# An attention and routed-FFN kernel moved from split products by 128 rows to plain fp32 products by batches of 256

**Profiler page.** One profiled execution on the slowest core, in us unless ns is written; L12 is line 12 of the kernel. 1 busy time (PEld: TensorE's weight loads), 2 busy tenths in 40 slices (PEclk: granted clock), 3 DMA queues, 4 the chain that ended last, 5 costly groups with the idle time before them and its releaser, 6 DMA issues.

```text
span 1327.4 us, 56976 instructions
## 1 busy us (share of the span) xinstructions
PE 1217.2 (92%) x22390; PEld 1017.8 (77%) x22391; DVE 1007.4 (76%) x2338; ACT 689.6 (52%) x1488; POOL 260.5 (20%) x251
## 2 busy tenths in 40 slices
PE   4689999999999999999999999999999749999996
PEld 3577788878888887888888878888887637788875
DVE  5777777777877777778777877777876547888885
ACT  2445544545555555455555555455554416666764
POOL 0400000000000000000000000000000137777775
PEclk9999999999999999999999999999999959999999
DMA  5012221121111121111121112111121014454442
GB/s 173 29 55 62 61 68 59 59 51 59 51 59 53 65 72 51 59 51 59 51 65 53 59 51 73 60 61 51 59 75 42 26 37 118 125 147 138 143 137 55
DMA packets 80452, 93.77 MB, mean 71 GB/s; under 512 B 21228, under 2 KB 64400, under 8 KB 80404
## 3 DMA queue, kind: packets, MB, share of 16 engines
q1 hardware_dynamic: 68004, 63.71, 15.4%
q0 software_dynamic: 12400, 29.42, 7.5%
HBM read 58.89 MB, written 36.29 MB: 72 GB/s over the span
## 4 chain that ended last, share of the span: by engine, by line
PE 34%; DVE 33%; issue 14%; POOL 6%; DMA 5%; ACT 5%; DVEq 1%; SPq 1%; POOLq 0%; ACTq 0%
PE bank L490 7%; PE bank L545 6%; PE bank L465 4%; POOL sb_arena L373 4%; PE bank L476 4%; PE bank L564 3%; DVE sb_hid_lo L1023 3%; PE bank L554 3%; DVE sb_arena L988 3%; DVE sb_arena L981 3%; DVE sb_arena L962 3%; DVE sb_rowmax L978 3%; ACT sb_arena L715 3%; PE bank L509 3%; DVE sb_z L990 3%
## 5 line engine op out<-in xcount | busy, mean ns | idle before, releaser
L761 ACT ACTIVATE sb_silu<-bank 128x256 f32<-128x256 f32 x256 | 98.2, 384 | 398.2 <-PE bank L545 397.1
L362 POOL DMA_INDIRECT slot_table<-sb_tokid,sb_slot x64 | 62.9, 982 | 953.7 <-DVE sb_hid L1018 875.6
L545 PE MATMUL bank<-sb_gu_hi_w,sb_y_hi 128*128 128x512 f32 x512 | 211.7, 413 | 5.6 <-POOL sb_down_lo L349 5.6
L545 PE MATMUL bank<-sb_gu_lo_w,sb_y_hi 128*128 128x512 f32 x512 | 204.0, 398 | 0.0
L545 PE MATMUL bank<-sb_gu_hi_w,sb_y_lo 128*128 128x512 f32 x512 | 203.4, 397 | 0.0
L564 PE MATMUL bank<-sb_down_hi,sb_hid_hi 128*128 128x256 f32 x512 | 169.6, 331 | 8.1 <-DVE sb_base L1088 6.0
L564 PE MATMUL bank<-sb_down_lo,sb_hid_hi 128*128 128x256 f32 x512 | 145.2, 284 | 0.0
L564 PE MATMUL bank<-sb_down_hi,sb_hid_lo 128*128 128x256 f32 x512 | 144.8, 283 | 0.0
L1023 DVE TENSOR_TENSOR sb_hid_lo<-bank,sb_hid_hi 128x256 fp32r<-128x256 f32 x256 | 106.9, 417 | 35.7 <-ACT sb_hid_hi L767 35.5
L1018 DVE TENSOR_TENSOR sb_hid<-bank,sb_silu 128x256 f32<-128x256 f32 x256 | 107.4, 420 | 33.5 <-ACT sb_silu L761 23.1
L554 PEld LDWEIGHTS bank<-sb_consts,sb_hid 128*128 128x128 f32 x512 | 64.3, 141 | 88.5 <-DVE sb_hid L1018 36.3
(11 more groups left out here) (139 smaller groups left out, 2620.8 us busy)
## 6 DMA issues: line engine op xcount, KB each, us to landing
sb_arena<-in_xT SPq DMA_DIRECT2D x32, 256.0 KB, 2.7
sb_base<-in_x SPq DMA_DIRECT2D x32, 256.0 KB, 3.4
sb_e_gu<-in_gate_up SPq DMA_DIRECT2D x16, 512.0 KB, 4.2
routed_rows<-sb_ys SPq DMA_DIRECT2D x32, 256.0 KB
y_rows<-sb_ys SPq DMA_DIRECT2D x32, 256.0 KB
routed_rows<-sb_base SPq DMA_DIRECT2D x32, 256.0 KB, 2.3
sb_e_down<-in_down SPq DMA_DIRECT2D x16, 256.0 KB, 3.6
sb_arena<-demod_rows SPq DMA_DIRECT2D x31, 128.0 KB, 3.3
```

Of the source, the lines that this page charges most:

```text
L362: pool.indirect_dma_start(slot_table[:, :], bass.IndirectOffsetOnAxis(slot[:, t:t + 1], 0), tokid[:, t:t + 1], None, bounds_check=TABLE - ...
L545: last = mm(ps_gu[g % 2][:, :], a[:, par, k, :], w[:, k, g, :], start=(k == 0 and n == 0), stop=(k == KT - 1 and n == 2))
L761: nc.scalar.activation(silu[:, g % 2, :], ps_gu[g % 2][:, 0:F], ACT.Silu)\
```

**Timings so far.**

| what | value |
|---|---|
| measured time, median of 3 (lowest, highest) | 1329.06 us (1326.43, 1330.29) |
| the profiled execution: its own time, span in the trace | 1329.27 us, 1327.4 us |
| busy over the span: TensorE, VectorE, ScalarE, GpSimd | 1217.2, 1007.4, 689.6, 260.5 us |
| busy from 400 to 700 us: TensorE, VectorE, ScalarE | 290.09, 236.67, 158.64 of 300 us |
| busy from 1045 to 1100 us: TensorE | 30.60 of 55 us |
| busy from 1100 to 1200 us: TensorE, VectorE, ScalarE, GpSimd | 95.55, 82.94, 65.79, 76.84 of 100 us |
| mean granted TensorE clock, share of full speed | 0.984 |

**Reference program.**

```python
def modulated_linear(x, s, aff_w, aff_b, w, b):
    style = s @ aff_w.T + aff_b
    w_mod = w[None, :, :] * style[:, None, :]
    demod = jax.lax.rsqrt(jnp.sum(w_mod * w_mod, axis=2) + EPS)
    w_mod = w_mod * demod[:, :, None]
    return jnp.einsum('bni,boi->bno', x, w_mod) + b
# attention between the 16 heads of one token: q = k = v
kx = modulated_linear(x, s, k_aff_w, k_aff_b, k_w, k_b).reshape(B, N, H, D)
scores = jnp.einsum('bnhd,bnjd->bnhj', kx, kx) / math.sqrt(D)
out = jnp.einsum('bnhj,bnjd->bnhd', softmax(scores), kx).reshape(B, N, F)
hidden = modulated_linear(out, s, o_aff_w, o_aff_b, o_w, o_b).reshape(-1, F)
# top 1 of 16 experts
logits = hidden @ router_w.T
scores = sigmoid(top_1(logits))                 # zero for the other experts
gate, up = split(einsum('nth,nhf->ntf', hidden * scores, gate_up_proj))
expert_sum = einsum('ntf,nfh->nth', up * silu(gate), down_proj).sum(axis=0)
shared = silu(hidden @ shared_gate_w.T) * (hidden @ shared_up_w.T) @ shared_down_w.T
return x + shared + expert_sum
```

**Change tried.** The shared network works on a whole batch of 256 tokens at a time, with plain fp32 operands, and computes the hidden values already turned: the weights are the stationary side and the 256 tokens the moving one. The turning of hidden rows and every split into high and low parts are removed. Attention takes 256 tokens at a time with products of other shapes: 32 by 16 in the first product, 32 by 64 in the second, from keys and values that ScalarE lays apart with zeros between. The routed stage multiplies by the expert's weights where they lie, at an address that TensorE's sequencer reads for each tile. The list of routed tiles is made on all partitions within the last batch, and the first routed rows are gathered and turned there. The memory layout and the orders of the other engines follow. The diff is cut to its core; the old order of TensorE's work is in the kernel above, and of the new one only the added lines stand here.

```diff
-        gu_hi_w = sb("gu_hi_w", [P, KT, G, 2 * F], F32R)
-        gu_lo_base = -(-nc.sbuf_base // 32) * 32
-        gu_lo_w = sb("gu_lo_w", [P, KT, G, 2 * F], F32R)
-        down_hi = sb("down_hi", [P, JT, F], F32R)
-        down_lo = sb("down_lo", [P, JT, F], F32R)
+        w_gate = sb("w_gate", [P, KT, SF])
+        w_up = sb("w_up", [P, KT, SF])
+        w_down = sb("w_down", [P, JT, F])
         e_gu = sb("e_gu", [P, EXPERTS, KT, 2 * EF])
...
-            def weight_low(n):
-                pool.wait_ge(sem("weights_hi"), 3 * (n + 1))
-                js = slice(n * JT // SPLITS, (n + 1) * JT // SPLITS)
-                for h, whole in ((0, whole_gate), (1, whole_up)):
-                    half = slice(h * F, (h + 1) * F)
-                    nc.gpsimd.tensor_tensor(gu_lo_w[:, :, n, half], whole[:, :, n * F:(n + 1) * F],
-                                    gu_hi_w[:, :, n, half].bitcast(F32), ALU.subtract)\
-                        .then_inc(sem("weights_lo"), 1)
-                nc.gpsimd.tensor_tensor(down_lo[:, js, :], whole_down[:, js, :], down_hi[:, js, :].bitcast(F32),
-                                ALU.subtract).then_inc(sem("weights_lo"), 1)
...
-            def gram(m):
-                wait(pe, "keysum_ready", m + 1)
-                wait(pe, "s_taken", m)
-                pe.sem_inc(sem("products_passed"), 1)
-                for pr in range(PAIRS):
+            def gram(m, half):
+                if half == 0:
+                    wait(pe, "keyT_ready", m + 1)
+                    wait(pe, "s_taken", m)
+                    wait(pe, "ys_ready", BT * (m - 1))
+                    pe.sem_inc(sem("products_passed"), 1)
+                for r in range(PAIRS // 2 * half, PAIRS // 2 * (half + 1)):
                     for q in range(Q):
-                        last = mm(ps_s[32 * q:32 * q + HEADS, 32 * pr:32 * pr + 32],
-                                  keysum[32 * q:32 * q + 32, HEADS * pr:HEADS * (pr + 1)],
-                                  keyT[32 * q:32 * q + 32, 32 * pr:32 * pr + 32],
+                        rows_ = slice(32 * q, 32 * q + 32)
+                        last = mm(ps_s[rows_, HEADS * r:HEADS * (r + 1)],
+                                  keyT[rows_, r, :, :].rearrange("p h s -> p (h s)"),
+                                  kT[rows_, HEADS * r:HEADS * (r + 1)],
                                   start=True, stop=True, tile_position=(32 * q, 32 * q), skip_group_check=True)
                 last.then_inc(sem("gram_done"), 1)
-            def attend(n):
-                wait(pe, "probT_ready", n + 1)
-                wait(pe, "val_ready", n + 1)
-                wait(pe, "o_taken", n)
-                pe.sem_inc(sem("products_passed"), 1)
-                for pr in range(PAIRS):
+            def attend(n, half):
+                if half == 0:
+                    wait(pe, "probT_ready", n + 1)
+                    wait(pe, "val_ready", n + 1)
+                    wait(pe, "o_taken", BT * n)
+                    pe.sem_inc(sem("products_passed"), 1)
+                for r in range(8 * half, 8 * half + 8):
                     for q in range(Q):
-                        last = mm(ps_o[32 * q:32 * q + HEADS, 32 * pr:32 * pr + 32],
-                                  probT[32 * q:32 * q + 32, 32 * pr:32 * pr + HEADS],
-                                  val[32 * q:32 * q + 32, 32 * pr:32 * pr + 32],
+                        rows_ = slice(32 * q, 32 * q + 32)
+                        last = mm(ps_o[rows_, 64 * r:64 * r + 64], probT[rows_, 32 * r:32 * r + 32],
+                                  val2[rows_, r, :, :].rearrange("p a e -> p (a e)"),
                                   start=True, stop=True, tile_position=(32 * q, 32 * q), skip_group_check=True)
                 last.then_inc(sem("av_done"), 1)
...
-            def shared_in(i, par, g):
-                if g == 0:
-                    wait(pe, "y_lo_ready", i + 1)
-                wait(pe, "hid_ready", G * i + g - 1)
+            def shared_in(b, j):
+                if j == 0:
+                    wait(pe, "y_ready", b + 1)
+                wait(pe, "hid_ready", JT * b + j - 1)
+                for h, w in enumerate((w_gate, w_up)):
+                    for k in range(KT):
+                        last = mm(ps_gu[j % 2][:, h * F:(h + 1) * F], w[:, k, j * P:(j + 1) * P], y[:, k, :],
+                                  start=(k == 0), stop=(k == KT - 1))
+                last.then_inc(sem("gu_done"), 1)
+            def shared_out(b, j):
+                wait(pe, "hid_ready", JT * b + j + 1)
+                if j == 0:
+                    wait(pe, "base_ready", b)
+                for t in range(BT):
+                    last = mm(ps_acc[:, t * F:(t + 1) * F], hid[:, j % HIDS, t * P:(t + 1) * P], w_down[:, j, :],
+                              start=(j == 0 and t == 0), stop=(j == JT - 1 and t == BT - 1),
+                              skip_group_check=True)
+                last.then_inc(sem("down_done"), 1)
...
+            def count_tiles():
+                pe.wait_ge(sem("more_ready"), 1)
+                mm(ps_k[:, HALF:HALF + EXPERTS], ones[:, :], more[:, :], start=True, stop=True)\
+                    .then_inc(sem("tiles_counted"), 1)
+            def turn_starts():
+                pe.wait_ge(sem("starts_ready"), 2)
+                for n in range(2):
+                    last = nc.tensor.transpose(ps_k[0:1, n * P:n * P + ROUTED], starts[0:ROUTED, n:n + 1],
+                                               ident[0:ROUTED, 0:ROUTED])
+                last.then_inc(sem("starts_turned"), 1)
...
-            def shared_turn(i, g):
-                wait(pe, "hid_ready", G * i + g + 1)
-                wait(pe, "hid_lo_ready", G * i + g)
-                for j in range(JG):
-                    last = nc.tensor.transpose(ps_h[:, j * P:(j + 1) * P], hid[:, g % 2, j * P:(j + 1) * P], ident)
-                last.then_inc(sem("hT_done"), 1)
-            def shared_out(i, g):
-                wait(pe, "hid_lo_ready", G * i + g + 1)
-                if g == 0:
-                    wait(pe, "base_ready", i)
-                for j in range(JG):
-                    for n, (a, w) in enumerate(((hid_hi, down_hi), (hid_hi, down_lo), (hid_lo, down_hi))):
-                        last = mm(ps_acc[:, 0:F], a[:, g % 2, j, :], w[:, JG * g + j, :],
-                                  start=(g == 0 and j == 0 and n == 0), stop=(g == G - 1 and j == JG - 1 and n == 2))
-                last.then_inc(sem("down_done"), 1)
...
+            def period(b, after=True, attend_on=True, gram_on=True, project_on=True, next_rank=False, listing=False,
+                       late_project=False):
+                n, m = b + 1, b + 2
+                shared_in(b, 0)
+                shared_in(b, 1)
+                if late_project:
+                    wait(pe, "ys_ready", BT)
+                    project(2)
+                    shared_out(b - 1, 7)
+                if listing:
+                    count_tiles()
+                if attend_on:
+                    attend(n, 0)
+                shared_in(b, 2)
+                if not listing:
+                    route_rank(b)
+                if attend_on:
+                    attend(n, 1)
+                shared_out(b, 0)
+                shared_in(b, 3)
+                if gram_on:
+                    gram(m, 0)
+                shared_out(b, 1)
+                if listing:
+                    turn_starts()
+                shared_in(b, 4)
+                if gram_on:
+                    gram(m, 1)
+                if attend_on:
+                    turn(n)
+                shared_out(b, 2)
+                shared_in(b, 5)
+                if attend_on:
+                    out_linear(n)
+                shared_out(b, 3)
+                shared_in(b, 6)
+                if attend_on:
+                    route_in(n)
+                shared_out(b, 4)
+                shared_in(b, 7)
+                if listing:
+                    first_rows()
+                shared_out(b, 5)
+                    project(m + 1)
+                shared_out(b, 6)
+                if next_rank:
+                    route_rank(b + 1)
...
             def routed(g, u, first_body, last_body):
                 i = UNROLL * g + u
+                at = expert_of(i)
                 if not (last_body and u == UNROLL - 1):
                     n = u + 1
                     wait(pe, f"gat_in{n % UNROLL}", 16 * (g + 1 + n // UNROLL))
-                    wait(pe, "rx_lo_ready", i)
+                    wait(pe, "rx_ready", i)
                     for k in range(KT):
                         last = nc.tensor.transpose(bank[n % 2][:, k * P:(k + 1) * P],
                                                    gat[:, n % UNROLL, k * P:(k + 1) * P], ident)
                     last.then_inc(sem("rx_done"), 1)
-                wait(pe, "rx_lo_ready", i + 1)
-                wait(pe, "gu_lo_ready", i + 1)
+                if first_body and u == 1:
```

(187 more changed lines are left out.)

756 lines of the change are left out of this document (288 added, 468 removed).

**Predicted.** The prediction took TensorE to bound the kernel nearly everywhere. From 1329 us it added 61 for the batches and 42 for the routed stage and took off 37 for changeover and start: 1395 us, range 1352 to 1432.

**Effect.** The kernel now needs 2.5% less time.

The kernel after takes 1295.54 us (median of 4, 1294.15 to 1296.33) where the kernel before takes 1329.67 us (median of 4): a ratio of 0.9746, 95% interval 0.9726 to 0.9766. The forecast was 1395 us, slower. The profiled executions span 1293.0 (after) and 1327.4 us (before). Four kernels of the experiments were run once each; differences of 43 us and more are read from them, while 13 runs of the kernel before lay between 1324.9 and 1355.6 us, the three above 1353 in a slow state of the chip.

The account below looks back on a forecast made before the run.

Parts of the forecast that it names:

- The price of a plain product: Shared network and routed stage on TensorE: a plain fp32 product of 256 columns costs 0.48 us, read from the projection.
- The balance of a batch: Shared network and attention on TensorE, per 256 tokens: +1.9 us net, +61 us over 32 batches.
- The gain on attention's second product: Attention: 128 small matmuls per batch become 64 with twice the columns, estimated 1.2 us less per batch.
- The waits for split hidden rows: Shared network: TensorE's wait, 0.48 us in the tile read, should mostly go.
- The routed stage: 80 routed tiles, bound by TensorE: six split products (1.40 us) become two plain ones (1.92 us), +42 us.
- The changeover: From 1045 to 1100 us: most of 24 us of waiting goes, as the tile list moves into the last batch; -22 us.
- The start: Start of the kernel: no weight split any more, -15 us.
- The other side: Whole kernel: both attention products halve, bubbles vanish, a batch takes about 30.6 us, total near 1310 us; faster given 0.07.

**Why the prediction was wrong.**

**Main cause.** The change is faster although its plain products are dearer, not because of them. Three measured kernels make a ladder. With all products made plain and the old pipeline of 128 rows kept, the time rose from 1329.7 to 1417.6 us, by 88. With the turning of the hidden rows and its copy left out as well, and four buffers for the hidden rows, it fell to 1338.5, by 79. The new pipeline as a whole, with the same plain products, takes 1295.5. So the largest piece is the side on which the tokens stand: with weights stationary and 256 tokens moving, the hidden rows come out already turned. Of the 79 us the turns themselves are 56 (0.88 us in each of 64 tiles); about 30 are attention's second product, which took 1.26 us per tile instead of 1.72, for a reason that was argued from the traces and not shown. The 43 us below that come from the rest of the pipeline. Two pieces of it were priced in the new kernel: attention's second product in half as many matmuls (31 us more when split in two again) and the list of routed tiles made within the last batch (8 us more when moved behind it). The pieces are not independent and need not add up. Counted by stretches of TensorE's time, the kernel after gains 28.8 us in the pipeline, where 28.6 us of waits for split hidden rows are gone, and 25.3 us in the changeover to the routed tiles; it loses 7.0 us at the start and 12.7 us in the routed tiles.

**The price of a plain product, the step that failed.** The prediction took 0.48 us for a plain product of 256 columns from the projection in the trace of before, two products in 0.96 us. The kernel after shows 0.432. In both traces a group of large products that is followed by attention's small matmuls takes 0.1 us more, once per group (two plain products 0.96 us there, 0.86 elsewhere), and the projection stood just there. The prediction charged that to each product: 48 per batch x 0.048 us x 32 batches = 74 us, and 4 per routed tile x 0.048 x 80 = 15 us. Those 89 us are most of the error of 99.5: with 0.432 in place of 0.48 the prediction's own sum comes to 1306 us, faster than before. That it then ends so near 1295.5 is partly luck, since the start was forecast 22 us too low and the routed stage and the waits together some 27 too high. The right price stood in the same trace, in the routed stage of the kernel before, where two plain products are followed by two turns of 128 columns (the timeline of TensorE before, first split products of the shared network, then the routed stage):

```profile
611.09 0.28 PE L564 MATMUL bank<-sb_down_lo,sb_hid_hi 128*128 128x256 f32 x1
...
611.56 0.28 PE L564 MATMUL bank<-sb_down_hi,sb_hid_lo 128*128 128x256 f32 x1
...
1096.32 1.02 PE L669 MATMUL bank<-sb_e_down,sb_rhT 128*128 x4
1097.18 0.38 PE L677 MATMUL bank<-sb_consts,sb_hid 128*128 128x128 f32 x2
```

That is 0.86 us for two (1096.32 to 1097.18). In that trace fp32r products of 256 columns start 0.118 us apart (five starts from 611.09 to 611.56), so a plain one costs 3.7 of them, and three split ones are the cheaper way. With three fp32r products in place of each plain one of the shared network in the new pipeline, and no low parts made, the kernel took 1184.7 us, 111 less. The Trainium skill's page "FP8 and Floating Point Precision", TensorE Precision Notes, says that true fp32 takes four passes through the array; the 3.7 is near that, if an fp32r product is counted as one pass.

**The balance of a batch.** The prediction had +1.9 us per batch for the change in the pipeline. The kernel after takes 30.95 us per batch against 31.4 typically and 31.7 on average before: -0.5 to -0.7. With the right price the shared products cost 48 x 0.432 = 20.7 us against the prediction's 19.4 for the split ones and their turns, +1.3 instead of +3.6. The gain on attention's second product, forecast as 1.2 per batch from one tile with 1.63 us, was 1.0 on the means from 200 to 900 us: from 2 x 1.52 to 2 x 1.03. When its matmuls were split in two again with the columns unchanged, a batch took 0.72 us more, so in the new layout their number counts. Part of the 1.0 is not their number, though: in the old pipeline without the turns, the old shape took 1.18 us wherever GpSimd's scatter of slot numbers did not run beside it, and the kernel after has the scatter beside none of these groups. By that, an estimate is 0.3 us for the shape and 0.7 for the scatter that moved; the prediction named only the shape. The waits for split hidden rows were undersized: 28.6 us over the kernel, 0.9 per batch and not 0.5, and all of it went.

**The routed stage.** Forecast +42 us, measured +12.7 (231.0 to 243.7). The price accounts for 15 us of the gap. The rest lies in the kernel before: its 80 tiles took 2.89 us each on the mean where undisturbed ones take 2.70. TensorE waited 6.4 us there in nine places for gathered rows, and up to 1094 us it ran at a granted clock of 0.52. After, an undisturbed tile takes 3.02 us, the mean is 3.05, and these waits are 0.4 us in all.

**The changeover** was sized nearly right: -22 forecast, 32.4 to 7.1 us measured, -25.

**The start** had the wrong sign. Without the weight split the forecast was -15 us, a term for which the prediction showed no row. The wait for that split, 5.6 us, did go, but the first shared product came 7.0 us later, at 54.4 us: ahead of it the new order takes a whole batch through attention, and a second one through its projection and first product, where the old order took tiles of 128 tokens.

**The other side.** The prediction's strongest way to a faster kernel, about 1310 us, had a batch of 30.6 us by both attention products halving. The batch came out at 30.95, but not in that way: the first product still takes about 2.4 us per batch.

**What to carry to other kernels.**

Read the price of an instruction from a run of its own kind, or from two places with different neighbours, before multiplying it by the 48 x 32 times that it occurs. Before adding a turn, look whether exchanging the stationary and the moving side gives the result turned already. A copy taken out of a chain can also have been a buffer: replace the buffers with it, as two against four made 131 us here.

**What the runs showed that was not expected.**

Behind the waits of the changeover TensorE's products cost more for some microseconds, so these waits cost more than their length. The kernel before, TensorE's timeline and one stretch with the granted clock after the five busy times:

```profile
1061.60 0.42 PE L564 MATMUL bank<-sb_down_lo,sb_hid_hi 128*128 128x256 f32 x1
1061.81 0.41 PE L564 MATMUL bank<-sb_down_hi,sb_hid_lo 128*128 128x256 f32 x1
...
1061.00:1066.00 5.00, 4.75 (x16) 4.10 (x17) 2.21 (x5) 0.49 (x2) 2.39 (x3) 0.50 0.01 0
```

Behind the wait of 5.95 us the granted clock is 0.50 of full speed, that is 1.2 GHz, and fp32r products of 256 columns start 0.21 us apart instead of 0.118. The Trainium skill's page "TensorE: Matmul & The Clock Gate", What's actually happening, has the same two levels, 1.2 and 2.4 GHz. In the kernel after, behind its wait of 2.79 us, the granted clock from 1036.0 to 1039.2 us is 0.50 too, and six plain products take 3.82 us (1036.72 to 1040.54) where six at 0.432 take 2.59.

The small matmuls of attention did not have one price: 64 of the same shape took from 1.18 us to over 1.7 at full clock. In the traces the dearer ones are those beside which GpSimd's scatter of slot numbers ran. A run that moves only the scatter would show whether it is the cause.
